# Gated products shared out anew: four of six pieces on GpSimd as 32-bit integers

## The edit

In `mix_phase` pieces 2 to 5 of each unit are multiplied on GpSimd: ScalarE converts both factors to 32-bit integers in place (over the gate values and over the up values loaded from DRAM), and GpSimd writes the integer product over the gate factor. For pieces 0 and 1 ScalarE converts the gate factor to 16 bits as before, VectorE converts the up factor itself and writes it as 32-bit integers to PSUM, and multiplies. All peaks stay on VectorE. The order of all of this is written out for four units. `gate` then holds 32-bit integers, which `down_phase` reads as such. `down_phase` finds the overall peak by a transpose and a matmul of TensorE with VectorE's help, where an all-reduce of GpSimd did it, and adds the result of a tile two tiles after its rounding instead of one.

```diff
@@ -1770,6 +1771,8 @@
 
     UNIT = 1024
     UNITS = IMAGES * SEQ // UNIT
+    OWN = 2
+    POOLED = FC - OWN
     with ExitStack() as ctx:
         def sb(name, shape, dt=F32):
             return ctx.enter_context(nc.sbuf_tensor(f"mix_{name}", shape, dt))
@@ -1779,46 +1782,77 @@
 
         gate, sc = keep["gate"], keep["scales"]
         up_rows = keep["up_back"]
-        up_int = sb("up_int", [P, 3, UNIT], I16)
-        gate_int = sb("gate_int", [P, 3, UNIT], I16)
+        up_int = ctx.enter_context(nc.psum_tensor("mix_up_int", [P, OWN, UNIT], I32))
+        gate_int = sb("gate_int", [P, OWN, UNIT], I16)
+        up_whole, gate_whole = up_rows.bitcast(I32), gate[:].bitcast(I32)
         top = sb("top", [P, 8])
-        scale_steps, up_ready = sem("scale_steps"), sem("up_ready")
-        gate_ready, mixed = sem("gate_ready"), sem("mixed")
+        pool_spare = sb("pool_spare", [P, 1])
+        scale_steps, up_ready, up_whole_ready = sem("scale_steps"), sem("up_ready"), sem("up_whole_ready")
+        gate_ready, pool_gate_ready = sem("gate_ready"), sem("pool_gate_ready")
+        mixed, pool_mixed = sem("mixed"), sem("pool_mixed")
         loaded = keep["up_loaded"]
         unread = ctx.enter_context(nc.psum_tensor("mix_unread", [P, 512], F32))
         block = ctx.enter_context(nc.Block())
 
+        def part(u, oc):
+            return gate[:, oc, u * UNIT:(u + 1) * UNIT]
+
+        def whole_part(u, oc):
+            return gate_whole[:, oc, u * UNIT:(u + 1) * UNIT]
+
         @block.tensor
         def _(pe):
-            pe.wait_ge(mixed, FC * UNITS - 3)
-            unread_products(nc, unread, keep["identity"][:, :], keep["ffn_down"][:, 0], 9)
+            pe.wait_ge(pool_mixed, POOLED * UNITS)
+            unread_products(nc, unread, keep["identity"][:, :], keep["ffn_down"][:, 0], 5)
 
         @block.sync
         def _(sp):
             for u in range(1, UNITS):
-                for oc in range(FC):
-                    sp.wait_ge(up_ready, FC * (u - 1) + oc + 1)
+                for oc in (0, 1, 2, 3, 4, 5):
+                    if oc < OWN:
+                        sp.wait_ge(up_ready, OWN * (u - 1) + oc + 1)
+                    else:
+                        sp.wait_ge(pool_mixed, POOLED * (u - 1) + oc - OWN + 1)
                     sp.dma_start(up_rows[:, oc], keep["up_dram"][:, oc, u * UNIT:(u + 1) * UNIT]).then_inc(loaded[oc], 16)
 
         @block.gpsimd
         def _(pool):
             pool.wait_ge(scale_steps, 2)
             nc.gpsimd.partition_all_reduce(top[:, 2:4], top[:, 0:2], P, MAX_ALL).then_inc(scale_steps, 1)
+            nc.gpsimd.tensor_tensor(pool_spare[:], keep["consts"][:, 3:4], keep["consts"][:, 3:4], ALU.add)
+            for u in range(UNITS):
+                for oc in range(OWN, FC):
+                    k = oc - OWN
+                    pool.wait_ge(pool_gate_ready, POOLED * u + k + 1)
+                    pool.wait_ge(up_whole_ready, POOLED * u + k + 1)
+                    nc.gpsimd.tensor_tensor(whole_part(u, oc), whole_part(u, oc), up_whole[:, oc], ALU.mult).then_inc(pool_mixed, 1)
 
         @block.scalar
         def _(act):
             act.wait_ge(scale_steps, 9)
 
-            def step(u, i, s, has, late):
-                for oc in range(FC):
-                    wait_for(act, loaded[oc], 16 * (u + 1))
-
-                    wait_for(act, mixed, FC * u + oc - 2)
-                    nc.scalar.activation(up_int[:, oc % 3], up_rows[:, oc], ACT.Copy, scale=sc[:, 5:6]).then_inc(up_ready, 1)
-                    nc.scalar.activation(gate_int[:, oc % 3], gate[:, oc, bass.ds(u * UNIT, UNIT)], ACT.Copy,
-                                         scale=sc[:, 4:5]).then_inc(gate_ready, 1)
-
-            over(act, step, (UNITS,), 0, 2)
+            def whole_up(u, oc):
+                act.wait_ge(loaded[oc], 16 * (u + 1))
+                nc.scalar.activation(up_whole[:, oc], up_rows[:, oc], ACT.Copy, scale=sc[:, 5:6]).then_inc(up_whole_ready, 1)
+
+            def whole_gate(u, oc):
+                wait_for(act, mixed, OWN * (u - 1) + oc + 1)
+                nc.scalar.activation(gate_int[:, oc], part(u, oc), ACT.Copy, scale=sc[:, 4:5]).then_inc(gate_ready, 1)
+
+            def pool_gate(u, oc):
+                nc.scalar.activation(whole_part(u, oc), part(u, oc), ACT.Copy, scale=sc[:, 4:5]).then_inc(pool_gate_ready, 1)
+
+            for u in range(UNITS):
+                pool_gate(u, 2)
+                whole_up(u, 2)
+                pool_gate(u, 3)
+                whole_up(u, 3)
+                whole_gate(u, 0)
+                pool_gate(u, 4)
+                whole_up(u, 4)
+                whole_gate(u, 1)
+                pool_gate(u, 5)
+                whole_up(u, 5)
 
         @block.vector
         def _(dve):
@@ -1840,28 +1874,37 @@
             nc.vector.tensor_tensor(sc[:, 5:6], top[:, 0:1], sc[:, 0:1], ALU.mult).then_inc(scale_steps, 1)
             dve.wait_ge(scale_steps, 9)
 
+            def whole_up(u, oc):
+                dve.wait_ge(loaded[oc], 16 * (u + 1))
+                wait_for(dve, mixed, OWN * (u - 1) + oc + 1)
+                nc.vector.tensor_scalar(up_int[:, oc], up_rows[:, oc], sc[:, 5:6], None, ALU.mult).then_inc(up_ready, 1)
+
             def product(u, oc):
-                wait_for(dve, up_ready, FC * u + oc + 1)
-                wait_for(dve, gate_ready, FC * u + oc + 1)
-                nc.vector.tensor_tensor(gate[:, oc, bass.ds(u * UNIT, UNIT)], gate_int[:, oc % 3], up_int[:, oc % 3],
-                                        ALU.mult).then_inc(mixed, 1)
+                dve.wait_ge(up_ready, OWN * u + oc + 1)
+                dve.wait_ge(gate_ready, OWN * u + oc + 1)
+                nc.vector.tensor_tensor(whole_part(u, oc), gate_int[:, oc], up_int[:, oc], ALU.mult).then_inc(mixed, 1)
 
             def peak(u, oc):
-                wait_for(dve, mixed, FC * u + oc + 1)
-                nc.vector.tensor_reduce(keep["out_peaks"][:, oc, bass.ds(u, 1)], gate[:, oc, bass.ds(u * UNIT, UNIT)],
-                                        AX.X, ALU.max, apply_absolute_value=True)
-
-            def step(u, i, s, has, late):
-                for oc in range(FC):
-                    if has(0):
-                        product(u, oc)
-
-                    if oc and has(0):
-                        peak(u, oc - 1)
-                    if not oc and has(1):
-                        peak(u - 1, FC - 1)
-
-            over(dve, step, (UNITS,), 1, 2)
+                if oc < OWN:
+                    dve.wait_ge(mixed, OWN * u + oc + 1)
+                else:
+                    dve.wait_ge(pool_mixed, POOLED * u + oc - OWN + 1)
+                nc.vector.tensor_reduce(keep["out_peaks"][:, oc, u:u + 1], whole_part(u, oc), AX.X, ALU.max, apply_absolute_value=True)
+
+            for u in range(UNITS):
+                whole_up(u, 0)
+                whole_up(u, 1)
+                if u:
+                    peak(u - 1, 5)
+                    peak(u - 1, 1)
+                peak(u, 2)
+                product(u, 0)
+                peak(u, 3)
+                peak(u, 0)
+                product(u, 1)
+                peak(u, 4)
+            peak(UNITS - 1, 1)
+            peak(UNITS - 1, 5)
 
 
 LATE_TILES = 6
@@ -1881,7 +1924,7 @@
         def sem(name):
             return ctx.enter_context(nc.semaphore(f"down_{name}"))
 
-        h_all, gate, w_down, sc = keep["h"], keep["gate"], keep["ffn_down"], keep["scales"]
+        h_all, gate_whole, w_down, sc = keep["h"], keep["gate"][:].bitcast(I32), keep["ffn_down"], keep["scales"]
         rooms = keep["x"][:].rearrange("p t d -> p (t d)")
         FIRST_LATE, PEEL = 4, 4 + LATE_TILES
         ring = rooms[:, 0:4 * FC * TILE].rearrange("p (k c t) -> p k c t", k=4, c=FC)
@@ -1897,6 +1940,8 @@
             sem("scale_steps"), sem("rounded"), sem("whole_ready"), sem("down_done"), sem("added"))
         set_up, fused = sem("set_up"), sem("fused")
         late_rounded = sem("late_rounded")
+        row = sb("row", [P, P + 2])
+        top_turned, top_spread, row_ready = sem("top_turned"), sem("top_spread"), sem("row_ready")
         pool_spare = sb("pool_spare", [P, 1])
         block = ctx.enter_context(nc.Block())
 
@@ -1907,8 +1952,6 @@
 
         @block.gpsimd
         def _(pool):
-            pool.wait_ge(scale_steps, 1)
-            nc.gpsimd.partition_all_reduce(top[:, 1:2], top[:, 0:1], P, MAX_ALL).then_inc(scale_steps, 1)
             nc.gpsimd.memset(constants["rms_eps"][:], RMS_EPS)
             nc.gpsimd.memset(constants["half_eps"][:], RMS_EPS / 2)
             nc.gpsimd.memset(constants["three_halves"][:], 1.5)
@@ -1937,6 +1980,11 @@
 
         @block.tensor
         def _(pe):
+            pe.wait_ge(scale_steps, 1)
+            pe.transpose(kv[0:1, 0:P], top[:, 0:1], identity[:, :]).then_inc(top_turned, 1)
+            pe.wait_ge(row_ready, 2)
+            pe.matmul(kv[:, P:P + 1], row[0:1, 0:P], row[0:1, P:P + 1], start=True, stop=True).then_inc(top_spread, 1)
+
```

(18 more changed lines are left out.)

## What the kernel has to compute

```python
def act_qdq(x):
    qmax = 2.0 ** (16 - 1) - 1.0
    scale = jnp.maximum(jnp.max(jnp.abs(x)) / qmax, 1e-12)
    return jnp.clip(jnp.round(x / scale), -qmax - 1.0, qmax) * scale

up = act_qdq(x @ lpbq_dequant(w_up).T)
gate = act_qdq(x @ lpbq_dequant(w_gate).T)
sig = fixed_qdq_u16(jax.nn.sigmoid(gate))
gate = act_qdq(gate * sig)
o = act_qdq(gate * up)              # the gated products; one scale for the whole tensor
return o @ lpbq_dequant(w_down).T
```

## Where the time went without the edit

| | before |
|---|---|
| time, median of 3 (us) | 1176.4 (1174.45 to 1177.21) |
| profiled execution, its own time (us) | 1178.19 |
| span of the profile (us) | 1176.4 |
| TensorE matmul busy | 1060.5 us (90%) |
| VectorE busy | 948.1 us (81%) |
| ScalarE busy | 763.5 us (65%) |
| GpSimd busy | 355.4 us (30%) |
| granted TensorE clock, mean | 0.962 of full speed |
| from 490.2 to 548.0 us: VectorE / ScalarE / GpSimd / TensorE busy | 54.46 / 50.38 / 0.00 / 6.65 us |

### Its profile

One profiled execution on the slowest core, in us unless ns is written; L12 is line 12 of the kernel. 1 busy time (PEld: TensorE's weight loads), 2 busy tenths in 40 slices (PEclk: granted clock), 3 DMA queues, 4 the chain that ended last, 5 costly groups with the idle time before them and its releaser, 6 DMA issues. The chain is left out here.

```text
span 1176.4 us, 29626 instructions
## 1 busy us (share of the span) xinstructions
PE 1060.5 (90%) x8293; PEld 728.8 (62%) x8293; DVE 948.1 (81%) x2999; ACT 763.5 (65%) x1930; POOL 355.4 (30%) x1154
## 2 busy tenths in 40 slices
PE   7999999998799999305999999999999998899998
PEld 5667777775444444104787555555555555799997
DVE  3999898987477699897545799999999997777774
ACT  2777787777343599894432778778777778444442
POOL 1145556552000000000002434444445543443340
PEclk9999999999799999757999999999999999899999
DMA  5111111100000046582000100000000000000000
GB/s 215 55 43 54 41 53 40 53 27 1 1 0 0 34 172 211 179 254 75 1 0 1 45 1 0 0 0 2 3 1 0 0 0 2 11 28 23 26 27 32
DMA packets 24013, 50.22 MB, mean 43 GB/s; under 512 B 3569, under 2 KB 8977, under 8 KB 23953
## 3 DMA queue, kind: packets, MB, share of 16 engines
q1 hardware_dynamic: 23664, 48.72, 12.6%
q10 hardware_dynamic: 288, 0.79, 0.2%
HBM read 32.72 MB, written 16.78 MB: 42 GB/s over the span
## 5 line engine op out<-in xcount | busy, mean ns | idle before, releaser
L1202 PE MATMUL layer_pj<-ffn_gate,layer_xT 128*128 128x384 f32 x256 | 99.7, 512 | 1.4 <-ACT layer_xT L1278 1.4
L362 PE MATMUL patch_hy<-patch_w_patch,patch_patches 128*128 128x256 f32 x384 | 90.3, 386 | 4.3 <-DMA patch_patches<-in_patches 3.6
L1589 PE MATMUL wide_prod<-x_all,ffn_gate 128*128 (+1 forms) x192 | 85.5, 602 | 0.7 <-ACT x_all L1622 0.7
L1589 PE MATMUL wide_prod<-x_all,ffn_up 128*128 (+1 forms) x192 | 82.6, 592 | 0.0
L362 PEld LDWEIGHTS patch_hy<-patch_w_patch,patch_patches 128*128 128x128 f32 x384 | 71.6, 193 | 14.5 <-DMA patch_patches<-in_patches 5.9
L1944 PE MATMUL down_out<-ffn_down,x_all 128*128 128x256 f32 x312 | 70.9, 389 | 4.3 <-ACT x_all L1928 4.1
L1284 ACT ACTIVATE layer_probs<-layer_sc 128x512 f32<-128x512 f32 x128 | 69.5, 595 | 1.9 <-PE layer_sc L1224 0.4
L1944 PEld LDWEIGHTS down_out<-ffn_down,x_all 128*128 128x128 f32 x312 | 59.3, 194 | 15.7 <-ACT x_all L1928 5.4
L1378 POOL TENSOR_TENSOR layer_sumsq<-layer_sumsq,layer_half_eps 128x20 f32<-128x20 f32 x64 | 17.8, 278 | 160.4 <-ACT layer_guess L1321 160.4
L1589 PEld LDWEIGHTS wide_prod<-x_all,ffn_up 128*128 128x128 f32 x192 | 36.5, 190 | 45.9 <-issue 44.2
L1628 ACT COPY gate<-wide_prod 128x512 f32 (+1 forms) x48 | 28.1, 585 | 56.1 <-PE wide_prod L1589 56.1
(11 more groups left out here) (286 smaller groups left out, 3101.1 us busy)
## 6 DMA issues: line engine op xcount, KB each, us to landing
up_rows_dram<-wide_magic_x SPq DMA_DIRECT2D x48, 256.0 KB, 2.0
x_all<-up_rows_dram SPq DMA_DIRECT2D x24, 512.0 KB, 4.4
patch_patches<-in_patches SPq DMA_DIRECT2D x31, 384.0 KB, 3.0
out<-experts_result SPq DMA_DIRECT2D x32, 128.0 KB, 1.7
patch_w_patch<-in_w_patch ACTq DMA_DIRECT2D x2, 384.0 KB, 4.9
patch_ffn_raw<-in_ffn_gate SPq DMA_DIRECT2D x1, 768.0 KB, 7.1
patch_ffn_raw<-in_ffn_up SPq DMA_DIRECT2D x1, 768.0 KB, 8.4
patch_ffn_raw<-in_ffn_down SPq DMA_DIRECT2D x1, 768.0 KB, 9.8
```

The lines of the kernel that those rows point to most:

```text
L362: mm = pe.matmul(hy[:, 0:D], patches[:, s, c], w_patch[:, c], start=c == 0, stop=c == PC - 1)
L1202: mm = pe.matmul(pj[:, 0:QKV], xT[:, s, c], w_qkv[late][:, c], start=c == 0, stop=c == KC - 1)
L1589: mm = pe.matmul(prod[:, oc], w[:, c, oc * P:(oc + 1) * P], x_all[:, bass.ds(g * TPG, TPG), c * P:(c + 1) * P], start=c == 0, stop=c == KC ...
```

## Measured

Change in run time: -0.57%.

| | before | after |
|---|---|---|
| time, median (us) | 1174.18 (8 runs) | 1168.35 (8 runs, 1165.70 to 1172.13) |
| after / before | | 0.9943, 95% interval 0.9928 to 0.9958 |
| span of the profile (us) | 1176.4 | 1165.8 |
| VectorE / ScalarE / GpSimd busy (us) | 948.1 / 763.5 / 355.4 | 939.9 / 757.0 / 395.0 |

The change makes the kernel 0.57% faster, 0.42% to 0.72%, about 6.7 us of 1174.18 by the ratio (the two medians alone lie 5.8 us apart). The two profiled executions differ by 10.6 us; 1.6 us of that lie ahead of the products phase and 1.0 us behind the down phase, where the two kernels do the same work, so the profiles overstate the gain and are used for where it lies.

A forecast was written before the change was run, and what follows sets the result against it. VectorE's turns were taken to bound the products phase: 4.4 us saved there, about 1 us lost on the maximum but mostly absorbed, perhaps 1 us saved by later addition; 5.4 us in sum, 1171 us, range 1164 to 1180.

The forecast's parts named there:

- the products phase: First conversion to last peak: ends near 543.4 instead of 547.8, 4.4 us saved.
- The mechanism: Products phase: VectorE's back-to-back turns set it; 40 instead of 48 are 9.2 us fewer, not all arriving.
- the later addition: Down phase: adding a tile's result two tiles late instead of one saves perhaps 1 us.
- The wait at the start of the phase: Products phase: GpSimd's first element-wise operation comes 8.62 us after the all-reduce; VectorE stands still about 7 us.
- VectorE's pace: Products phase: each VectorE turn, conversions into PSUM included, costs 1.15 us.
- The size of a product on GpSimd: Products phase: 1.9 us per 1024 elements at 1.65 ns each; 16 products are 30 us, not the limit.
- The forecast's way to a slower kernel: Products phase: integer products of about 3.4 us on GpSimd end it 5.5 us later, 1182 us; slower 0.14.
- The maximum over TensorE: Down phase: costs about 1 us more than GpSimd's all-reduce, mostly absorbed by TensorE's later 3.09 us table wait.

## Looking back

### Why the prediction was right, and where its terms were off

It forecast 5.4 us less; about 6.7 us were measured (ratio 0.9943, 0.9928 to 0.9958). The mechanism was right; two of its terms, the products phase and the later addition, were sized too small.

**The main cause** is that VectorE has 40 turns (operations of 1.14 us on a piece of 128 x 1024) in the products phase instead of 48, and nothing else sets that phase. With 8 turns put back on VectorE, everything else of the change kept, the kernel took 1175.76 us instead of 1168.35, and the phase 60.47 us instead of 51.63. GpSimd's 16 products, 37.8 us of work, and ScalarE's 40 conversions, 42.1 us, run beside it. In the profiles VectorE's work in the phase falls from 54.46 to 45.82 us and its idle time grows from 3.14 to 5.81, which leaves 5.97 us.

**The wait at the start of the phase.** The forecast was that GpSimd's first element-wise operation comes 8.62 us after the all-reduce, as in the down phase before, and that VectorE then stands still about 7 us. It came after 7.01 us, and VectorE waited 5.76. With the all-reduce replaced by an element-wise operation, and the switch made in the stage before, the wait was 2.27 us and the kernel took 1164.18 us: 3.5 us of what the 8 turns could give are lost to the switch by the profile, about 4 us by the times. The Trainium skill, "GPSIMD Engine Reference", section 2.1 (Instruction dispatch), says that the first call to freshly loaded code pays about 6 us that no instruction in the profile shows. The 7.01 us of this trace agree in kind and are longer. The traces show two MODIFY_POOL_CONFIG instructions on GpSimd's queue ahead of each such wait (at 487.2 us here), and none where GpSimd stays with one kind of work; what happens in the 7 us they don't show. The phase shrank by 5.97 us where 4.4 were forecast; about 1.2 us of that miss are the first product, which came 8.24 us after the phase's start and not 9.4, and the rest is mostly VectorE's pace of 1.14 us, put at 1.15 because an early wait of 0.82 us had been counted into it.

**The size of a product on GpSimd** was put at 1.9 us, from operations of 192 elements at 1.65 ns each. A product of 1024 took 2.35 us, 2.1 ns an element. The forecast's way to a slower kernel was an integer product of about 3.4 us, a size that no run shows; the doubt was put on the integers, and that was the wrong place: with float products it was 2.32 us. The operations of 192 elements each had one operand that is broadcast, the products have two full ones; that this is the difference was only argued, not tried. The Trainium skill, "GPSIMD Engine Reference", section 3.1 (Elementwise), states about 2.6 cycles an element for two inputs; by its 1.2 GHz an estimate of 2.2 us for 1024 elements, near the trace. The miss cost little, since GpSimd isn't the limit.

**The maximum over TensorE** was priced at 1 us more and cost 1.11 us in the profile (2.79 us from the first operation of the down phase to the first rounding, against 1.68). That most of it is absorbed, because both engines later wait for the tables of the next layer anyway, was also forecast, and the profiles bear it out: from the first operation of the down phase to the next stage the kernel before with only the later addition took 75.55 us, and two variants of the changed kernel, with the maximum over TensorE and the full clock in time, 75.00 and 75.34. What the forecast didn't say is what this part avoids: with GpSimd's all-reduce put back there, VectorE waited 6.76 us for it and the kernel took 1173.30 us. The switch is also paid from element-wise work to an all-reduce, and the kernel before had a row for it, at the first all-reduce behind its patches:

```profile
308.98 0.38 POOL L1567 PARTITION_ALL_REDUCE wide_top<-wide_top  x1 [8.49 <-issue]
```

Without the maximum over TensorE hardly anything of the gain is left (ratio 0.9989, 0.9974 to 1.0004).

**The addition two tiles late** was put at 1 us, with no row behind the figure, and that was too small. Added to the kernel before alone, it brought about 2.5 us (0.7 to 4.2, so 1 us isn't excluded by the time); undone in the changed kernel it cost about 1.5 us with overlapping intervals. TensorE's timelines show 3.5 us, in variants of the changed kernel with the full clock in time: with the earlier addition tiles 2 and 3 take it 7.02 us instead of 5.45, and the stretch behind them is 1.92 us longer. When the addition of tile t-1 stands directly behind the rounding of tile t, VectorE waits for TensorE's tile t-1 (once 3.57 us) before it can prepare and round tile t+1; TensorE then has only tile t, 2.7 us of work, to cover the addition, the extra work that VectorE does in the first tiles and ScalarE's conversion, and runs dry. The forecast read only the largest pause (3.09 us, tables) and not the small ones that follow it.

**Where it was lucky.** Its two terms that were too small were partly made up for in the profile by two losses that it didn't have: 1.11 us between the last peak and the down phase, a gap that was anything from 0.30 to 1.76 us in the variants' profiles, and about 1 us because TensorE's clock rose late.

**What stays open.** The profile gives the stretches from the first conversion to the next stage 8.02 us less, the times about 6.7. How much of the gain belongs to each part is known to about 2 us only: the two tiles' delay is 1.5 to 3.5 us of it, the products phase with its maximum the rest.

### What to carry to other kernels

When the busiest engine of a phase makes equal turns back to back, the gain of taking turns from it is their number times their pace, less the waits that the new order brings it; read those waits from the first use of the helping engine, not from its total. A helper such as GpSimd can pay for a switch of the kind of its work each time, here 7 us, so moving work there may oblige one to move something else away, and the two are to be costed as one. In a loop where one engine both feeds and drains another, put the draining step late enough that its wait never stands before the next feeding.

### What the runs showed of the hardware

GpSimd stood still for 6.8 to 7.3 us between an all-reduce and its next element-wise operation in every profile of the changed kernel and its variants, and for 8.62 us in the kernel before. In the other direction GpSimd stood still for 8.49 us ahead of the first all-reduce of the kernel before (7.3 to 8.6 us over all profiles), and VectorE waited 6.76 us for an all-reduce that followed the products, and 0.50 us for one that followed an all-reduce. Each of these long waits, and none of the short ones, has two MODIFY_POOL_CONFIG instructions on GpSimd's queue at the same source line, in either direction; beside that they stand only at the start of the kernel. A product of two 128x1024 operands took it 2.35 us as 32-bit integers and 2.32 us as floats.

TensorE's clock rose at different moments in kernels that gave it the same ten unread matmuls (operations whose results nobody reads) before the down phase. In the changed kernel's profile (stretch: TensorE matmul, weight loads, VectorE, ScalarE, GpSimd busy; granted clock, DMA share, GB/s):

```profile
536.70:541.30 4.60, 4.60 (x10) 3.19 (x10) 3.51 (x4) 0.00 (x0) 0.00 (x0) 0.50 0.00 0
541.30:543.10 1.80, 0.90 (x4) 0.57 (x3) 0.58 (x3) 0.00 (x0) 0.95 (x10) 0.50 0.03 5
543.10:548.40 5.30, 5.30 (x13) 4.22 (x14) 3.02 (x10) 1.58 (x2) 0.00 (x0) 0.50 0.92 296
548.40:559.20 10.80, 10.80 (x49) 9.23 (x47) 6.24 (x19) 3.38 (x4) 0.00 (x0) 0.97 0.11 36
```

and in the same kernel with each tile added one tile after its rounding instead of two:

```profile
535.50:539.30 3.80, 3.79 (x10) 2.80 (x10) 3.80 (x4) 0.00 (x0) 0.00 (x0) 0.63 0.00 0
539.30:540.90 1.60, 0.60 (x4) 0.40 (x4) 0.68 (x4) 0.00 (x0) 0.94 (x10) 1.00 0.00 0
540.90:543.70 2.80, 2.80 (x13) 2.17 (x12) 2.17 (x7) 0.86 (x2) 0.00 (x0) 1.00 0.82 272
```

TensorE had been idle for some 57 us before both. In the first it stayed at half clock (1.2 GHz) through the ten matmuls and through the twelve behind them, and these, unread themselves, held the first real tile until 548.40, 3.98 us after the first rounding instead of 1.56; in the second the full clock (2.4 GHz) was there by 539.30, and the down phase began at 539.70. More than half of the delay fell into the pause for the next layer's tables: the changed kernel's stretch from the first rounding to the next stage is 1.0 us longer than that of its variant without the all-reduce ahead of the products (73.54 and 72.52), whose clock was full in time. The twelve unread matmuls behind the maximum show the two cases again in other variants: 5.49 us in the one with eight more turns on VectorE, 2.86 us in the one with float products. What decides the moment wasn't tried.
